# Vision-transformer layer on eight cores: the queries of two tiles in one set of products, another order of the attention blocks, and GpSimd's fills and four loads moved

**Profiler page.** The page is one execution under the profiler, slowest core; times in us unless marked ns, Lnnn a source line. Parts: engine busy times, 40 slices in busy tenths (PEclk is TensorE's granted clock), DMA queues, the critical chain, the costliest instruction groups (busy, mean ns, idle before and its releaser), DMA issues.

```text
span 54.9 us, 1767 instructions; the slowest of 8 cores (54.1 to 54.9 us)
## 1 busy us (share of the span) xinstructions
PE 47.2 (86%) x554; PEld 37.7 (69%) x554; DVE 32.3 (59%) x96; ACT 24.8 (45%) x70; POOL 31.4 (57%) x62
## 2 busy tenths in 40 slices
PE   0999939999999999997998999999999999976300
PEld 0999927567766765986787799798899694833100
DVE  1001981099579946777782595393854089789430
ACT  0440000032410004297589979268479963687200
POOL 3997946505845270433099778888794015267800
PEclk9999999999999999999999999999999999999997
DMA  0298999999861000000000000000000000000053
GB/s 0 23 273 167 184 277 263 252 305 269 292 244 54 0 12 0 0 0 0 0 0 6 12 6 0 12 0 0 0 12 0 0 0 0 0 6 12 0 140 87
DMA packets 2059, 3.99 MB, mean 73 GB/s; under 512 B 241, under 2 KB 914, under 8 KB 2050
## 3 DMA queue, kind: packets, MB, share of 16 engines
q1 hardware_dynamic: 1904, 3.78, 25.9%
q10 hardware_dynamic: 146, 0.10, 0.6%
HBM read 3.56 MB, written 0.31 MB: 71 GB/s over the span
## 4 chain that ended last, share of the span: by engine, by line
PE 69%; DMA 8%; DVE 6%; ACT 6%; issue 5%; ACTq 0%; DVEq 0%
PE ps L618 16%; PE ps L687 10%; DMA consts_sb<-consts 8%; PE ps L731 6%; PE ps L746 6%; PE ps L770 6%; PE ps L698 6%; DVE bkm L1051 4%; PE ps L653 3%; PE ps L635 3%; PE ps L719 3%; PE ps L712 2%; PE ps L759 2%; ACT KK L423 2%; PE ps L793 2%
## 5 line engine op out<-in xcount | busy, mean ns | idle before, releaser
L618 PE MATMUL ps<-wraw,xg 128*111 128x256 f32 (+1 forms) x36 | 8.7, 387 | 0.9 <-DVE xg L892 0.9
L325 POOL TENSOR_TENSOR rstd<-above,powers 111x1 f32<-111x1 f32 (+1 forms) x9 | 5.1, 568 | 5.1 <-DVE above L877 4.6
L618 PEld LDWEIGHTS ps<-wraw,xg 128*111 128x111 f32 (+1 forms) x36 | 5.9, 172 | 3.1 <-issue 1.8
L626 PE MATMUL ps<-ones 128*128 128x128 f32 x26 | 5.9, 396 | 1.4 <-POOL ones L346 1.4
L407 ACT ACTIVATE musig_t<-ps 3x111 f32<-3x111 f32 (+1 forms) x3 | 0.7, 246 | 13.9 <-PE ps L644 13.9
L687 PE MATMUL ps<-hT,wa 128*128 128x111 f32 (+1 forms) x48 | 6.5, 278 | 0.5 <-ACT hT L414 0.4
L687 PEld LDWEIGHTS ps<-hT,wa 128*128 128x128 f32 x48 | 5.8, 191 | 1.2 <-issue 1.2
L626 PEld LDWEIGHTS ps<-ones 128*128 128x128 f32 x26 | 5.3, 298 | 1.6 <-issue 1.6
L423 ACT ACTIVATE KK<-ps,bkm,consts_sb 128x111 f32<-128x111 f32 (+1 forms) x12 | 4.2, 434 | 2.5 <-PE ps L687 2.5
L927 DVE TENSOR_REDUCE mx<-ps 101x16 f32<-101x592 f32 x4 | 3.1, 774 | 2.5 <-PE ps L719 2.4
L1048 DVE COPY xg<-consts_sb 128x6 f32<-128x6 f32 x1 | 2.2, 2209 | 3.9 <-DMA consts_sb<-consts 3.9
(11 more groups left out here) (106 smaller groups left out, 104.4 us busy)
## 6 DMA issues: line engine op xcount, KB each, us to landing
wraw<-w_proj SPq DMA_DIRECT2D x3, 256.0 KB, 5.6
wa<-w_attn SPq DMA_DIRECT2D x1, 768.0 KB, 11.7
xc<-x_cols SPq DMA_DIRECT2D x2, 333.0 KB, 8.8
tokr<-token_rows SPq DMA_DIRECT2D x1, 336.0 KB, 8.8
wa<-w_attn SPq DMA_DIRECT2D x1, 256.0 KB, 11.7
ft<-ffn_t SPq DMA_DIRECT2D x1, 256.0 KB, 10.9
out<-res SPq DMA_DIRECT2D x2, 112.0 KB, 1.9
xc<-x_cols SPq DMA_DIRECT2D x1, 222.0 KB, 4.0
```

The source lines that it names most:

```text
L325: ins = pool.tensor_tensor(rstd[n][0:r, t:t + 1], above[n][0:r, t:t + 1], powers[0:r, 1:2], ALU.pow)
L618: mm = pe.matmul(ps[0:PROJ_COLS[t], bank_of["proj", t, 0], 0:D], xg[t][:, k, :], wraw[:, k, :], start=(k == 0), stop=(t == 0 and k == KC - 1))
L626: pe.matmul(ps[:, k_bank, 0:P], ones[:], ones[:], start=True, stop=True)
```

**Timings so far.**

| | before |
|---|---|
| time, median of 3 runs | 56.35 us (56.33 to 56.7) |
| the profiled execution's own time | 56.4 us |
| its span, slowest core | 54.9 us (cores: 54.1 to 54.9) |
| TensorE busy | 47.2 us (86%) |
| VectorE busy | 32.3 us (59%) |
| ScalarE busy | 24.8 us (45%) |
| GpSimd busy | 31.4 us (57%) |
| share of the chain that ended last | PE 69%, DMA 8%, DVE 6%, ACT 6%, issue 5% |

**Computes.**

```python
# patches (b, 36, 768) of x (64, 3, 96, 96); D = 256, 16 heads of 16, 37 tokens per image
z = _layernorm(patches, ln1_g, ln1_b)
z = jnp.einsum('bnp,pe->bne', z, W_proj) + b_proj
z = _layernorm(z, ln2_g, ln2_b)
h = jnp.concatenate([cls, z], axis=1) + pos_emb

def attn(x):                       # Q, K, V = proj(x @ W.T + b), causal, with decay by distance
    scores = jnp.einsum('bhid,bhjd->bhij', Q, K) / jnp.sqrt(jnp.float32(hd))
    scores = jnp.where(causal, -jnp.inf, scores) + decay
    out = jnp.einsum('bhij,bhjd->bhid', _softmax(scores), V)
    return out.transpose(0, 2, 1, 3).reshape(B, T, D) @ Wo.T + bo

h = h + attn(_layernorm(h))
# ffn: rows of lhs and columns of rhs quantised to int8 by their largest value, product, scaled back
h = h + ffn(_layernorm(h), rhs)
```

**Patch.** The queries of the second and third tile are computed together, 222 rows at once, once both tiles' hT are there; the block order on TensorE and the evacuation order on ScalarE are rewritten for it. Two products of ones ahead of the projection go. GpSimd's fills of V's ones, of probs, res and minus_round move behind later steps. SyncE waits for the first third of W_proj before it issues token_rows and every load after it. Three VectorE reorderings stand at the end.

```diff
--- before.py
+++ after.py
@@ -28,6 +28,9 @@
 LOAD_ROWS = [-(-r // 16) * 16 for r in ROWS]
 LOAD_FIRST = [sum(LOAD_ROWS[:t]) for t in range(TILES)]
 MAXR = max(LOAD_ROWS)
+Q_ROWS = (ROWS[0], ROWS[1] + ROWS[2])
+Q_IMGS = (slice(0, TILE_IMGS[0]), slice(TILE_IMGS[0], IMGS))
+Q_TILES = (1, TILES)
 BLOCKS = IMGS // 2
 SLOT = 64
 SPAN = SLOT + TOKENS
@@ -48,7 +51,7 @@
 SC = 96
 PROJ_COLS = [SC + 2] + ROWS[1:]
 PAIR = 2 * (HD + 1)
-WARM_UP = 10
+WARM_UP = 9
 
 
 SCORE, OUT_BANK, RING = 0, 4, [5, 6, 7]
@@ -196,16 +199,15 @@
 
 
     PE_ORDER = ([("proj", 0), ("proj", 1), ("proj", 2), ("ht", 0), ("k", 0), ("v", 0), ("ht", 1), ("q", 0), ("k", 1)]
-                + [("score", 0), ("ht", 2), ("q", 1), ("k", 2), ("score", 1), ("pt", 0), ("q", 2), ("v", 1), ("pv", 0)]
-                + [("score", 2), ("pt", 1), ("v", 2), ("pv", 1), ("score", 3), ("pt", 2), ("v", 3), ("pv", 2)]
-                + [("ot", 0), ("ot", 1), ("pt", 3), ("wo", 0), ("ot", 2), ("pv", 3), ("wo", 1), ("ot", 3), ("fq", 0)]
+                + [("score", 0), ("ht", 2), ("v", 1), ("k", 2), ("q", 1), ("pt", 0), ("score", 1), ("v", 2), ("pv", 0)]
+                + [("score", 2), ("pt", 1), ("v", 3), ("pv", 1), ("score", 3), ("pt", 2), ("ot", 0), ("pv", 2)]
+                + [("ot", 1), ("wo", 0), ("pt", 3), ("ot", 2), ("pv", 3), ("wo", 1), ("ot", 3), ("fq", 0)]
                 + [("wo", 2), ("qt", 0), ("fs", 0), ("qt", 1), ("ff", 0), ("ff", 1), ("qt", 2), ("ff", 2)])
     MUSIG_BANK = (OUT_BANK, SCORE + 1, SCORE + 2)
     TURNED_BANK = ((SCORE, SCORE + 2), (SCORE + 1, SCORE + 2), (SCORE + 3, SCORE))
 
 
-    HOME = {("ht", 2, 0): 7, ("q", 1, 0): 5, ("k", 2, 0): 6, ("pt", 0, 0): 7, ("pt", 0, 1): 5, ("q", 2, 0): 6,
-            ("v", 1, 0): 7}
+    HOME = {("ht", 2, 0): 7, ("v", 1, 0): 5, ("k", 2, 0): 6, ("q", 1, 0): 7, ("pt", 0, 0): 5, ("pt", 0, 1): 6}
     IDLE = {("qt", 0): 1}
     HALVES = (("ot", BLOCKS - 1), ("qt", TILES - 1))
     bank_of, before, holder = {}, {}, {}
@@ -239,6 +241,7 @@
                 sp.dma_start(wraw[:, third * part:third * (part + 1), :].rearrange("p k d -> p (k d)"),
                              w_proj[:, third * part * D:third * (part + 1) * D]).then_inc(s_wproj[part], 16)
             load_columns(1)
+            sp.wait_ge(s_wproj[0], 16)
             sp.dma_start(tokr[:].rearrange("p a d -> p (a d)"), token_rows).then_inc(s_tokr, 16)
             load_columns(2)
             sp.dma_start(wa[:, 0:3].rearrange("p w k d -> p (w k d)"), w_attn[:, 0:3 * DC * D]).then_inc(s_wqkv, 16)
@@ -349,12 +352,6 @@
             pool.memset(powers[:, 1:2], -0.5).then_inc(s_powers, 1)
             pool.memset(hT[:], 0.0).then_inc(s_clear, 1)
             step(pool.memset(V[:], 0.0))
-            for e in range(2):
-                pool.memset(V[SLOT * e:SLOT * (e + 1), :, :, e, HD], 1.0).then_inc(s_clear, 1)
-                pool.wait_ge(s_clear, 2 + e)
-            pool.memset(probs[:], 0.0).then_inc(s_clear, 1)
-            pool.memset(res[:], 0.0).then_inc(s_clear, 1)
-            pool.memset(minus_round[:], -ROUND).then_inc(s_clear, 1)
             pool.wait_ge(s_powers, 2)
             deviation_of_patches(0)
             pool.tensor_copy(decayb[:], masks).then_inc(s_masks, 1)
@@ -362,6 +359,10 @@
                 pool.tensor_tensor(rep[:, SLOT * a:SLOT * (a + 1)], ident[:, 0:SLOT], ident[:, SLOT:P],
                                    ALU.add).then_inc(s_masks, 1)
             pool.tensor_copy(identb[:], ident[:]).then_inc(s_masks, 1)
+            for e in range(2):
+                pool.memset(V[SLOT * e:SLOT * (e + 1), :, :, e, HD], 1.0).then_inc(s_clear, 1)
+                pool.wait_ge(s_clear, 2 + e)
+            pool.memset(probs[:], 0.0).then_inc(s_clear, 1)
             pool.wait_ge(s_tokr, 16)
             pool.tensor_tensor(pos[:], tokr[:, 1, :], tokr[:, 2, :], ALU.add).then_inc(s_pos, 1)
             deviation_of_patches(1)
@@ -374,6 +375,8 @@
             root(3, 1)
             root(2, 2)
             root(3, 2)
+            pool.memset(res[:], 0.0).then_inc(s_clear, 1)
+            pool.memset(minus_round[:], -ROUND).then_inc(s_clear, 1)
             centred_weights()
             for t in range(TILES):
                 residual_rows(t)
@@ -460,11 +463,12 @@
                                ps[:, bank_of["qt", t, 0], 0:DC * P].rearrange("p (c n) -> p c n", c=DC)
                                [:, :, 0:ROWS[t]], ACT.Identity, bias=minus_round[:]).then_inc(s_qt, 1)
 
-            def q_evac(t):
-                act.wait_ge(s_q_mm, t + 1)
-                for c in range(DC):
-                    act.activation(Q[:, c, imgs(t), :],
-                                   ps[:, bank_of["q", t, 0], c * ROWS[t]:(c + 1) * ROWS[t]]
+            def q_evac(g):
+                act.wait_ge(s_q_mm, g + 1)
+                n = Q_ROWS[g]
+                for c in range(DC):
+                    act.activation(Q[:, c, Q_IMGS[g], :],
+                                   ps[:, bank_of["q", g, 0], c * n:(c + 1) * n]
                                    .rearrange("p (i n) -> p i n", n=TOKENS), ACT.Identity,
                                    bias=sm[:, BQ + c:BQ + c + 1]).then_inc(s_q, 1)
 
@@ -517,31 +521,30 @@
             musig_evac(2)
             ht_evac(0)
             k_evac(0)
+            ht_evac(1)
             v_evac(0)
-            ht_evac(1)
             q_evac(0)
             k_evac(1)
             ht_evac(2)
-            q_evac(1)
+            v_evac(1)
             exponentials(0)
             k_evac(2)
+            q_evac(1)
             pt_evac_first(0)
             pt_evac(0)
+            v_evac(2)
             exponentials(1)
-            q_evac(2)
-            v_evac(1)
             pt_evac_first(1)
             pt_evac(1)
             exponentials(2)
-            v_evac(2)
+            v_evac(3)
             pt_evac_first(2)
             pt_evac(2)
+            ot_evac(0)
             exponentials(3)
-            v_evac(3)
-            ot_evac(0)
             pt_evac_first(3)
+            pt_evac(3)
             ot_evac(1)
-            pt_evac(3)
             ot_evac(2)
             square_sum(0)
             ot_evac(3)
@@ -676,17 +679,27 @@
                                       ident[0:ROWS[t], 0:ROWS[t]])
                 mm.then_inc(s_ht_mm, 1)
 
-            def qk(kind, t):
-                which, signal = (0, s_q_mm) if kind == "q" else (1, s_k_mm)
-                k_bank = bank(kind, t, 0)
+            def queries(g):
+
+                k_bank, n = bank("q", g, 0), Q_ROWS[g]
+                pe.wait_ge(s_ht, Q_TILES[g])
+                for c in range(DC):
+                    for k in range(DC):
+                        mm = pe.matmul(ps[:, k_bank, c * n:(c + 1) * n], wa[:, 0, k, c * P:(c + 1) * P],
+                                       hT[:, k, Q_IMGS[g], 0:TOKENS], start=(k == 0), stop=(k == DC - 1))
+                mm.then_inc(s_q_mm, 1)
+
+            def keys(t):
+
+                k_bank = bank("k", t, 0)
                 pe.wait_ge(s_ht, t + 1)
                 if t == 0:
                     pe.wait_ge(s_wqkv, 16)
                 for c in range(DC):
                     for k in range(DC):
-                        mm = pe.matmul(ps[:, k_bank, c * ROWS[t]:(c + 1) * ROWS[t]], wa[:, which, k, c * P:(c + 1) * P],
+                        mm = pe.matmul(ps[:, k_bank, c * ROWS[t]:(c + 1) * ROWS[t]], wa[:, 1, k, c * P:(c + 1) * P],
                                        hT[:, k, imgs(t), 0:TOKENS], start=(k == 0), stop=(k == DC - 1))
-                mm.then_inc(signal, 1)
+                mm.then_inc(s_k_mm, 1)
 
             def v(b):
 
@@ -703,7 +716,7 @@
             def score(b):
                 t = TILE_OF_IMG[2 * b + 1]
                 bank("score", b, 0)
-                pe.wait_ge(s_q, DC * (t + 1))
+                pe.wait_ge(s_q, DC * (1 if t == 0 else 2))
                 pe.wait_ge(s_k, 2 * DC * (t + 1))
                 if b == 0:
                     pe.wait_ge(s_masks, 4)
@@ -798,7 +811,6 @@
             pe.wait_ge(s_ones, 1)
             ones_products(WARM_UP, SCORE + 3)
             turned_rows(0)
-            ones_products(1, SCORE + 3)
             proj(0, 0)
             proj(0, 1)
             norm_rows(0)
@@ -817,14 +829,11 @@
             norm_rows(2)
             ones_products(1, SCORE + 1)
             centre(2)
-            units = dict(ht=ht, v=v, score=score, pt=pt, pv=pv, wo=wo, qt=qt, ff=ff, fq=fq_turn, fs=fs_spread, ot=ot)
+            units = dict(q=queries, k=keys, ht=ht, v=v, score=score, pt=pt, pv=pv, wo=wo, qt=qt, ff=ff, fq=fq_turn, fs=fs_spread, ot=ot)
             for kind, i in PE_ORDER:
                 if kind == "proj" or (kind, i) == ("ht", 0):
                     continue
-                if kind in ("q", "k"):
-                    qk(kind, i)
-                else:
-                    units[kind](i)
+                units[kind](i)
 
         @block.vector
         def _(dve):
@@ -1047,10 +1056,10 @@
             dve.wait_ge(s_const, 16)
```

(6 more changed lines are left out.)

**After the run.** New time over old: 1.0218, so slower.

The changed kernel takes 57.66 us (median of 4 runs, 57.58 to 58.09), the kernel before 56.53 us beside it (56.33 to 56.8). The ratio is 1.0218 (95% interval 1.0187 to 1.025): slower by some 1.2 us. The profiled execution took 58.09 us with a span of 56.6 us on its slowest core, against 54.9 us before. The last result on VectorE ends at 53.60 us instead of 52.52; the other 0.6 us of the span lies behind it, where the stores took 2.2 to 2.4 us to land instead of 1.7 to 1.9.

The account below looks back on a forecast made before the run. TensorE was taken to bound the kernel from first projection to last output projection; 1.3 + 0.6 + 0.4 - 0.7 = 1.6 us, cut to 1.35 for a start not wholly carried through, gave 55.0 us, 8 in 10 between 54.0 and 56.4.

Parts of the forecast that it names:

- New gaps, 0.7 us: Third block's pv, fourth block and larger query evacuation: gaps from evacuations covered by less work take back 0.7 us.
- The start, 1.3 us: First scaling ends near 6.3 us, first projection starts near 6.7, second tile's columns come as much earlier: 1.3 us gained.
- Merged queries, 0.6 us: Middle of TensorE's list: two query sets of 111 rows become one of 222, about 1.62 us, saving 0.6 us.
- The wait for hT, 0.4 us: TensorE's wait for the second hT goes, as its evacuation now precedes that of V: 0.4 us gained.
- The way to the other side: Moved probs fill holds second scaling until about 12 us; new gaps exceed savings by 0.8: 57.1 us; slower by over 1%, 0.11.

**Why the prediction was wrong.**

The forecast was 55.0 us, faster by 1.35 us. The kernel became slower by 2.2%, some 1.2 us.

**The main cause of the slower time is where the new order puts the second block's scores.** The queries of two tiles in one set can begin only when the third tile's hT is there. The new order puts them behind the third tile's keys, and the second block's scores behind both and behind the first block's transposed probabilities. So these scores start at 32.42 us instead of 29.82. VectorE then waits 3.25 us for them with nothing else to do, and since all scores use the same four banks, the third block's scores wait for the subtraction of the second: they start at 35.73 us instead of 34.45. With the new order and the merged queries alone, on the old start, the kernel took 57.79 us against 56.34 before; with the merged queries then moved ahead of the third tile's keys and the second scores ahead of the first block's transposed probabilities, evacuations and banks to fit, it took 56.63 against 56.33. That one place is worth 1.16 of the 1.45 us by which the order loses. Which of its two moves does it was not run apart.

VectorE in the changed kernel, behind that wait:

```profile
33.35 0.78 DVE L936 TENSOR_REDUCE mx<-ps 101x16 f32<-101x592 f32 x1 [3.25 <-PE ps L732]
34.23 0.78 DVE L946 TENSOR_TENSOR probs<-ps,mx 101x592 f32<-101x592 f32 x1
```

Most of the 0.77 us for which TensorE then stands still lies behind the subtraction. Subtraction and products ended together, at 35.01 and 34.97 us, and the scores started 0.71 us later; with the new order alone it was 0.72 us (34.91 to 35.63). In the kernel before, the second block's scores came 0.67 us after the first block's subtraction (29.15 to 29.82), all but 0.14 us of it under other products. So here a subtraction has to be done some 0.7 us ahead to cost nothing. The program puts six waits in front of a score unit (four for its banks, one each for queries and keys); whether they are what takes the time, no run shows.

Point by point:

- *New gaps, 0.7 us.* This is the step that failed and turned the sign. It counted evacuations that lose the products in front of them, and did not follow the block chain: scores, maxima, subtraction, next scores. TensorE's idle time from the first tile's keys to the last output projection grew by 1.68 us (0.82 to 2.50), although a wait of 0.4 us in it went; 1.06 of the growth lies ahead of the third block's scores. The gaps that the forecast did name, at the third and fourth block's pv, are there: 0.28 us each. With only the end of the block order put back the changed kernel took 57.60 us instead of 57.66: the wait of the last pv went and that of the third grew from 0.28 to 0.45 us.
- *The start, 1.3 us.* This step failed too. The first scaling was done at 4.98 us instead of 7.58, where the forecast had 6.3, and the first projection began at 6.56, near the forecast 6.7. That the scaling beat the forecast was luck: 1.13 of the 2.60 us came from the constants, which in this execution were there at 4.22 us instead of 5.35. The earlier start was worth 0.24 us in the trace of the changed kernel and nothing clear of the noise in time: with the start alone changed, 56.68 us against 56.34 (ratio 0.9962 to 1.009). The false step was that holding back the later loads would bring the second tile's columns by as much. They landed at 10.75 us, and TensorE waited for them. On the eight cores the second scaling, which needs them, starts at 10.42 to 11.22 us, before the change at 10.25 to 11.08.
- *A second gate behind it.* With the start alone changed and two of the three loads of W_proj left out, the second tile's columns were there at 8.2 us, and the kernel still took 56.25 us. The trace puts this down to GpSimd: its moved fills, 0.54 and 1.81 us, now stand in its list ahead of the sum of position rows, the second tile's deviation and the first tile's root, and VectorE waits 1.37 us for that root. The fills had been taken out of one wait and put in front of another. No run moved them behind that root, so this gate is read from the trace alone.
- *Merged queries, 0.6 us.* Right in size: one set of 222 columns took 1.68 us against twice 1.11 for two of 111; the estimate was 1.62. TensorE's busy time from the first tile's keys to the last output projection fell by 0.37 us. The saving could not show while TensorE was waiting.
- *The wait for hT, 0.4 us.* It went. The keys of the second tile follow without a pause at 24.70 us instead of 25.50. But TensorE now stands idle 0.27 us behind them, and the first block's scores start 0.49 us sooner (26.06 us instead of 26.55), of which 0.24 is the start.
- *The way to the other side.* The forecast's rival, 57.1 us, came near the time, but half of its mechanism was wrong: it had the moved fill of probs hold up the second scaling. It did not: that scaling took 0.85 us with the fill under it (10.55 to 12.36 us) and 0.85 without. What the fills do hold up are VectorE's copies and tensor_scalar operations: the copy of six columns took 2.21 us while GpSimd was filling and 0.17 without; the third tile's normalisation, a tensor_scalar, took 0.41 us before and 0.77 with the fill of res beside it. The 1.82 us of the first scaling, from which the forecast took its reading, were spent behind such copies and the bias masks, all of which ended at 7.56 to 7.58 us. On core 2 of the kernel before, where the constants were there at 4.50 us, the copies were through before the fill of probs began at 5.02, and the scaling took 0.61 us beside it. The Trainium skill, page "SBUF — State Buffer", section "Who interferes with whom", says that copies and tensor_scalar operations of VectorE can take the port pair that it shares with GpSimd and then block or are blocked for a whole instruction, while an instruction with two inputs from SBUF contends only with a GpSimd instruction that reads SBUF. By that rule the rival had no ground, and the trace agrees with its 0.85 us in both kernels. The rival's other half, new gaps that outweigh the saved products, is what happened.

**What to carry to other kernels.**

Merging two sets of products saves the engine's time, but the merged set starts with the later of its inputs and ends with the sum of both. Before taking the saving, follow the first thing that needs only the earlier half: here the second block's scores came 2.6 us later for 0.5 us of products, and still 1.3 us later in the better of the two orders. And when work is moved out of one wait, look at what stands behind it in the same engine's list at the new place; a start that comes sooner is worth only as much as the next transfer and the next engine's list let through.

**What the runs showed of the hardware that was not expected.**

Transfers stopped for a moment in the middle of the loads while three issued loads had not landed. Throughput on the slowest core in 40 slices of 0.2 us from 4 to 12 us, first before, then after:

```profile
GB/s 316 246 236 133 133 102 113 195 369 287 113 102 92 123 184 328 310 253 286 322 234 240 235 239 216 304 270 326 262 260 316 283 250 162 223 246 342 327 352 312
```

```profile
GB/s 389 328 277 205 51 20 0 0 123 133 72 113 167 221 146 194 218 261 350 326 373 246 298 287 304 280 245 218 220 203 145 225 294 263 338 250 252 283 339 370
```

In the changed kernel the engines moved 51, 20, 0 and 0 GB/s from 4.8 to 5.6 us, with the second and third part of W_proj and the second tile's columns issued by 3.34 us and landing only later, the columns at 10.75. The wait of SyncE is not what makes the hole: it is in the kernel before as well, on other cores. On core 3 of the kernel before, with no such wait and token_rows already issued, the rate in the same four slices was 133, 20, 0 and 0 GB/s; on its slowest core it fell only to 92. What does make the hole is open.

Each core's loads land at a time of its own in every execution: the constants were there between 4.50 and 5.35 us on the eight cores of the kernel before. A start that hangs on a load is therefore better read from all eight cores than from the slowest one alone.
